# Engine orders redrawn around the first chunk of an embedding-pair tower on one core

**Profile.** One profiled execution on the slowest core, in us unless ns is written; L12 is line 12 of the kernel. 1 busy time (PEld: TensorE's weight loads), 2 busy tenths in 40 slices (PEclk: granted clock), 3 DMA queues, 4 the chain that ended last, 5 costly groups with the idle time before them and its releaser, 6 DMA issues. The chain is left out here.

```text
span 67.5 us, 1038 instructions
## 1 busy us (share of the span) xinstructions
PE 61.5 (91%) x330; PEld 34.2 (51%) x330; DVE 42.1 (62%) x119; ACT 32.2 (48%) x76; POOL 39.5 (59%) x46
## 2 busy tenths in 40 slices
PE   3998799999999999919998989999999999999960
PEld 1322122322233233504327846678888998996930
DVE  1002598899999469990999999838963054321320
ACT  0703999989999765495211212113255642010600
POOL 6078778678688688687687788687688600000000
PEclk9999999999999999999999999999999999999999
DMA  0989999999999999999999992111101010000000
GB/s 0 210 279 349 363 391 420 387 376 389 374 395 398 380 374 385 393 377 374 358 384 375 361 298 60 19 33 35 19 19 39 19 19 0 0 0 0 0 0 1
DMA packets 6762, 14.60 MB, mean 216 GB/s; under 512 B 1891, under 2 KB 2534, under 8 KB 6758
## 3 DMA queue, kind: packets, MB, share of 16 engines
q1 hardware_dynamic: 5046, 13.21, 53.6%
q0 software_dynamic: 1280, 1.31, 7.1%
q10 hardware_dynamic: 432, 0.03, 0.4%
HBM read 14.55 MB, written 0.00 MB: 216 GB/s over the span
## 5 line engine op out<-in xcount | busy, mean ns | idle before, releaser
L257 POOL DMA_INDIRECT rows_b<-in_big_table,idx x40 | 38.4, 959 | 13.6 <-issue 11.9
L656 PE MATMUL bank<-z_t,w_s 128*128 128x256 f32 (+2 forms) x112 | 24.0, 357 | 1.7 <-ACT z_t L303 1.7
L406 DVE TENSOR_REDUCE parts<-table 128x20 f32<-128x1280 f32 (+2 forms) x15 | 20.2, 1347 | 2.6 <-DMA table<-in_small_tables 2.5
L617 PE MATMUL bank<-filler 128*128 128x512 bf16 x63 | 19.4, 421 | 1.1 <-DVE filler L371 1.1
L656 PEld LDWEIGHTS bank<-z_t,w_s 128*128 128x128 f32 x112 | 16.9, 190 | 4.7 <-issue 3.6
L271 ACT ACTIVATE onehot<-bank 128x1024 bf16<-128x1024 f32 (+1 forms) x15 | 14.0, 1015 | 2.8 <-PE bank L601 2.8
L617 PEld LDWEIGHTS bank<-filler 128*128 128x128 bf16 x63 | 5.0, 104 | 8.8 <-issue 6.2
L303 ACT COPY z_t<-bank 128x256 f32<-128x256 f32 (+1 forms) x8 | 3.2, 395 | 9.6 <-PE bank L652 9.6
L710 PE MATMUL bank<-w_s,h 128*128 128x256 f32 x32 | 7.6, 381 | 0.0
L430 DVE TENSOR_TENSOR masked<-bank,col_mask 128x512 bf16<-128x512 f32 (+1 forms) x8 | 5.5, 686 | 3.2 <-PE bank L628 1.6
L443 DVE TENSOR_TENSOR z<-s 128x128 f32<-128x128 f32 (+11 forms) x23 | 6.0, 273 | 1.8 <-ACT s L285 1.6
(11 more groups left out here) (34 smaller groups left out, 30.9 us busy)
## 6 DMA issues: line engine op xcount, KB each, us to landing
table<-in_small_tables SPq DMA_DIRECT2D x9, 640.0 KB, 13.0
w_s<-in_w SPq DMA_DIRECT2D x11, 256.0 KB, 14.3
table<-in_small_tables SPq DMA_DIRECT2D x5, 512.0 KB, 7.5
rows_b<-in_big_table,idx POOLq DMA_INDIRECT x40, 5.5
w_s<-in_w SPq DMA_DIRECT2D x1, 512.0 KB
ids_s<-in_ids_rep SPq DMA_DIRECT2D x3, 128.0 KB, 6.7
table<-in_small_tables SPq DMA_DIRECT2D x1, 320.0 KB, 16.8
tail<-in_tail_rows SPq DMA_DIRECT2D x1, 256.0 KB, 12.3
```

The source lines that it names most:

```text
L257: nc.gpsimd.indirect_dma_start(rows_b[:, t, f, :], None, big_tables[f], bass.IndirectOffsetOnAxis(ap=idx[:, i:i + 1], axis=0)).then_inc(ga ...
L406: nc.vector.tensor_reduce(parts[:, f:f + n, 0:c], src, AX.X, ALU.add).then_inc(rows_summed, 1)
L617: nc.tensor.matmul(into[:, :], filler[:, :], filler[:, :].unsqueeze(1).broadcast_to([P, B // P, P]), start=True, stop=True)
L656: w = nc.tensor.matmul(low[n][:, a:b], w1_s[:, slot(c, is_late), n * P:(n + 1) * P], z_t[:, c, a:b], start=c == 0, stop=last, skip_group_c ...
```

**Timings so far.**

- median of 3 runs: 68.98 us (68.75 to 69.34)
- profiled execution: time, span: 69.45 us, 67.5 us
- PE (TensorE matmul) busy: 61.5 us, 91% of the span
- DVE (VectorE) busy: 42.1 us, 62%
- ACT (ScalarE) busy: 32.2 us, 48%
- POOL (GpSimd) busy: 39.5 us, 59%
- granted TensorE clock: 0.999
- HBM read: 14.55 MB

**Computes.**

```python
e = jnp.stack([tbl_f[ids[:, f]] for f in range(39)], axis=1)   # 512 x 39 x 64
s = jnp.sum(e, axis=-1)                                         # 512 x 39
z = s[:, _ROW] * s[:, _COL]                                     # 741 pairs, i < j
h = jnp.concatenate([z, dense_ctx], axis=1)                     # 512 x 757
h = jnp.maximum(h @ W_top1 + b_top1, 0.0)                       # 512 x 512
h = jnp.maximum(h @ W_top2 + b_top2, 0.0)                       # 512 x 256
return h @ W_top3                                               # 512 x 1
```

**Patch.** It draws the orders of three engines anew and keeps the arithmetic; one semaphore (`pairs_made`) replaces four. On ScalarE one-hots and masks alternate from group 2 on, the copies of the first turned chunks stand ahead of the gathered sums of tile 1, and these go into two parts around the copies of sums 4 and 5. On VectorE the pairs among gathered sums, and those of the front groups with gathered sums, are made for tile 0 and tile 1 apart (`bigs_among`, `big_front`), where one operation made both. The cross pairs of groups 1 to 3 come ahead of the reduces of table 4, and the output steps (`finish`) go between the last gathered sums. On TensorE the second early chunk is turned and multiplied tile by tile (12 turns instead of 11), the late half of chunk 1 comes between the two, spreads and picks stand in another order, and 57 fillers take the place of 63.

```diff
             onehots(0)
             onehots(1)
-            onehots(2)
+            make_onehot(2, 0)
             make_mask(0)
-            onehots(3)
+            make_onehot(2, 1)
             make_mask(1)
+            make_onehot(3, 0)
+            make_mask(2)
+            make_onehot(3, 1)
             copy_sums(0)
-            make_mask(2)
+            make_mask(3)
+            make_onehot(4, 0)
             copy_dense()
-            onehots(4)
+            make_onehot(4, 1)
+            copy_sums(1)
             make_onehot(5, 0)
-            copy_sums(1)
+            make_mask(4)
             make_onehot(5, 1)
+            make_mask(5)
             make_onehot(6, 0)
-            make_mask(3)
+            copy_sums(2)
             make_onehot(6, 1)
-            make_mask(4)
-            copy_sums(2)
             make_onehot(7, 0)
-            make_mask(5)
             copy_sums(3)
             make_mask(6)
+            copy_turned(0, z_t[:, 0, :], B)
+            make_mask(7)
+            copy_turned(1, z_t[:, 1, 0:P], P)
+            copy_sums(4)
             sum_big(1, 0, 1)
-            make_mask(7)
-            copy_turned(0, z_t[:, 0, :], B)
-            sum_big(1, 1, 4)
-            copy_sums(4)
-            copy_turned(1, z_t[:, 1, 0:2 * P], 2 * P)
-            copy_turned(2, z_t[:, 2, 0:2 * P], 2 * P)
             copy_sums(5)
-            copy_turned(3, z_t[:, 1, 2 * P:B], 2 * P)
-            copy_turned(4, z_t[:, 3, 0:2 * P], 2 * P)
+            sum_big(1, 1, len(STEPS))
+            copy_turned(2, z_t[:, 1, 2 * P:B], 2 * P)
+            copy_turned(3, z_t[:, 1, P:2 * P], P)
+            copy_turned(4, z_t[:, 2, 0:2 * P], 2 * P)
             copy_sums(6)
-            copy_turned(5, z_t[:, 2, 2 * P:B], 2 * P)
+            copy_turned(5, z_t[:, 3, 0:2 * P], 2 * P)
             copy_sums(7)
             copy_turned(6, z_t[:, 4, 0:2 * P], 2 * P)
-            copy_turned(7, z_t[:, 5, 0:2 * P], 2 * P)
-            for n in range(0, 2):
-                relu1(0, n, 0, 2 * P)
-            copy_tile(8, 2, 3, 6)
-            for n in range(2, NB1):
-                relu1(0, n, 0, 2 * P)
-            for n in range(NB1):
-                relu1(1, n, 2 * P, 3 * P)
-            copy_tile(9, 3, 3, 5)
-            copy_tile(10, 3, 5, 6)
-            for n in range(NB1):
-                relu1(2, n, 3 * P, 4 * P)
+            copy_turned(7, z_t[:, 2, 2 * P:B], 2 * P)
+            copy_turned(8, z_t[:, 5, 0:2 * P], 2 * P)
+            relu1(0, 0, 0, 2 * P)
+            relu1(0, 1, 0, 2 * P)
+            copy_tile(9, 2, 3, 6)
+            relu1(0, 2, 0, 2 * P)
+            relu1(0, 3, 0, 2 * P)
+            relu1(1, 0, 2 * P, 3 * P)
+            relu1(1, 1, 2 * P, 3 * P)
+            relu1(1, 2, 2 * P, 3 * P)
+            relu1(1, 3, 2 * P, 3 * P)
+            copy_tile(10, 3, 3, 5)
+            copy_tile(11, 3, 5, 6)
+            relu1(2, 0, 3 * P, 4 * P)
+            relu1(2, 1, 3 * P, 4 * P)
+            relu1(2, 2, 3 * P, 4 * P)
+            relu1(2, 3, 3 * P, 4 * P)
...
+            WITHIN = {5: (4, 6), 6: (6, 7)}
...
+            def big_front(t):
+                dve.wait_ge(big_summed[t], 1)
+                dve.wait_ge(s_copied, FRONT)
+                outer(slice(t, t + 1), early["big", "front"], NS, NBIG, 0, groups[FRONT][0]).then_inc(pairs_made, 1)
+            def bigs_among(t):
+                dve.wait_ge(big_summed[t], 1)
+                outer(slice(t, t + 1), early["mid"], NS + FIVE, NBIG - FIVE, NS, FIVE)
+                diagonals(slice(t, t + 1), early, ("fives",), NS, FIVE, 2).then_inc(pairs_made, 1)
+            def early_group(g):
                 f0, n = groups[g]
-                return outer(EARLY, early["big", g], NS, NBIG, f0, n)
+                for t in (0, 1):
+                    dve.wait_ge(big_summed[t], 1)
+                cross(EARLY, early, g)
+                if g in WITHIN:
+                    within(EARLY, early, *WITHIN[g])
+                outer(EARLY, early["big", g], NS, NBIG, f0, n).then_inc(pairs_made, 1)
+            def late_group(g):
+                i = cross(LATE, late, g)
+                if g in WITHIN:
+                    i = within(LATE, late, *WITHIN[g])
+                i.then_inc(pairs_made, 1)
...
+            def all_steps(t):
+                dve.wait_ge(big_summed[t], 1)
+                for k in range(len(STEPS)):
+                    i = pair_step(t, k)
+                i.then_inc(pairs_made, 1)
+            def last_step(k):
+                dve.wait_ge(step_summed, k + 1)
+                pair_step(TILES - 1, k).then_inc(pairs_made, 1)
...
             sum_rows(3, 1)
+            split_mid(3)
             mask_picked(2)
-            split_mid(3)
-            cross(ALL, early, 1)
             split_low(3)
             sum_big(0)
+            cross(ALL, early, 1)
             mask_picked(3)
             cross(ALL, early, 2)
+            cross(ALL, early, 3)
+            within(ALL, early, 0, FRONT).then_inc(pairs_made, 1)
             sum_rows(4, 0)
-            cross(ALL, early, 3)
-            within(ALL, early, 0, FRONT).then_inc(early_rows, 1)
             sum_rows(4, 1)
             split_mid(4)
+            bigs_among(0)
             split_low(4)
             sum_rows(5, 0)
+            big_front(0)
             mask_picked(4)
             sum_rows(5, 1)
             split_mid(5)
-            dve.wait_ge(big_summed[0], 1)
-            dve.wait_ge(big_summed[1], 1)
-            outer(EARLY, early["big", "front"], NS, NBIG, 0, groups[FRONT][0]).then_inc(early_rows, 1)
+            late_group(4)
             split_low(5)
-            outer(EARLY, early["mid"], NS + FIVE, NBIG - FIVE, NS, FIVE)
-            diagonals(EARLY, early, ("fives",), NS, FIVE, 2)
-            cross(EARLY, early, 4)
-            big_early(4).then_inc(early_rows, 1)
+            sum_rows(6, 0)
             mask_picked(5)
-            sum_rows(6, 0)
-            cross(LATE, late, 4)
+            late_group(5)
+            big_front(1)
             sum_rows(6, 1)
-            cross(LATE, late, 5)
-            within(LATE, late, 4, 6).then_inc(late_rows, 1)
+            bigs_among(1)
             split_mid(6)
-            cross(EARLY, early, 5)
-            within(EARLY, early, 4, 6)
-            big_early(5).then_inc(early_rows, 1)
+            early_group(4)
             split_low(6)
+            early_group(5)
+            mask_picked(6)
             sum_rows(7, 0)
-            mask_picked(6)
             split_mid(7)
             split_low(7)
-            cross(LATE, late, 6)
-            within(LATE, late, 6, 7).then_inc(late_rows, 1)
-            cross(EARLY, early, 6)
-            within(EARLY, early, 6, 7)
-            big_early(6).then_inc(early_rows, 1)
+            early_group(6)
+            late_group(6)
             mask_picked(7)
-            cross(EARLY, early, 7)
-            big_early(7).then_inc(early_rows, 1)
-            cross(LATE, late, 7)
+            late_group(7)
+            early_group(7)
+            split_b2()
             sum_big(2)
-            dve.wait_ge(big_summed[2], 1)
-            for k in range(len(STEPS)):
-                i = pair_step(2, k)
-            i.then_inc(third_rows, 1)
-            split_b2()
-            for k in range(len(STEPS)):
-                sum_step(k)
-                dve.wait_ge(step_summed, k + 1)
-                i = pair_step(TILES - 1, k)
-                if k % 2:
-                    i.then_inc(last_rows, 1)
-            for t in range(TILES):
-                finish(t)
+            all_steps(2)
+            sum_step(0)
+            last_step(0)
+            sum_step(1)
+            last_step(1)
+            finish(0)
+            sum_step(2)
+            last_step(2)
+            finish(1)
+            sum_step(3)
+            last_step(3)
+            finish(2)
+            finish(3)
...
                     layer1(n, 0, False, 0, B)
 
-            def layer1_early(c, h, copied):
-                pe.wait_ge(w1_in[slot(c, False)], 16)
+            def layer1_chunk(c, is_late, h, t0, t1, copied, done=False):
+                pe.wait_ge(w1_in[slot(c, is_late)], 16)
                 pe.wait_ge(z_copied, copied)
                 for n in HALF[h]:
-                    layer1(n, c, False, 0, 2 * P, last=c == NCH - 1)
...
             spread(0)
             fill(3)
             spread_rows(1, 0)
-            fill(2)
+            fill(3)
             spread_rows(1, 1)
-            fill(2)
+            fill(3)
             spread_rows(2, 0)
-            fill(2)
+            fill(3)
             spread_rows(2, 1)
             fill(1)
             spread_cols(0)
+            fill(1)
             spread_rows(3, 0)
-            fill(2)
+            fill(1)
+            spread_cols(1)
+            pick(0)
+            fill(1)
             spread_rows(3, 1)
             fill(1)
-            pick(0)
-            spread_cols(1)
-            fill(4)
-            add_up(0)
-            fill(2)
             spread_cols(2)
```

(178 more changed lines are left out.)

**After the run.** Change in run time: +5.4%.

The changed kernel took 72.75 us (median of 4 runs, 72.44 to 73.67) against 68.87 us before (median of 4); the ratio is 1.0535, with a 95% interval of 1.0455 to 1.0615. It is slower by 3.9 us, and outside the range that was forecast.

A forecast was written before the change was run, and what follows sets the result against it. From 41 us TensorE was taken to bound the kernel, its tail moving with the last sums. Last mask 0.5 to 1 us later, less 0.2 for a turn: plus 0.3 to 0.8, taken as plus 0.2; 69.2 us, range 67.7 to 70.5.

The forecast's parts named there:

- Layer 1 starts at 27 us: Opening: chunk 0's copy moves ahead of five gathered sums, third pick and mask come sooner; layer 1 about 3 us earlier.
- The sum: End of kernel: last mask 0.5 to 1 us later, less 0.2 for a turn, plus 0.3 to 0.8; taken plus 0.2.
- The middle gives the gain back: Between layer 1's start and the last sums: VectorE feeds TensorE, pairs wait, last mask 0.5 to 1 us after 43.81.
- leans long: Whole estimate: the rough chain of latencies was thought too long, so plus 0.3 to 0.8 us was taken as plus 0.2.
- TensorE's lack of work: Middle, between 33 and 46 us: TensorE was expected to idle some 3 to 4 us.
- VectorE's idles are partly filled: VectorE: its idles of 1.59 and 1.54 us were to be partly filled, while all table reduces of about 1.4 us stay.
- pairs made by tile cost 0.6 us more in small operations: VectorE: making pairs by tile was to add about 0.6 us of small operations.
- The strongest way to slower: Middle: waiting for ScalarE's late gathered sums holds VectorE and both halves of late chunk 1; time ends at 70.5 us.

**Why the prediction was wrong.**

The forecast was 69.2 us (67.7 to 70.5), nearly no change: an opening that gains, and a middle that gives it back. The kernel took 72.75 us, 3.9 us more than before.

**The main cause is in two parts, and both come with TensorE having too little to do.** First, the new order of the middle (pairs made by tile, late pairs of groups 4 and 5 ahead of the early ones, sums of group 5 used straight behind their mask) costs 2 us. Where the granted clock was 1.00 throughout, the span was 68.9 us after and 66.5 to 67.4 before. With the new opening kept, three fillers put into a gap of 0.70 us in it and the old middle put back behind it, the kernel took 68.44 us, 0.9922 times the time before (0.9889 to 0.9956), with spans of 66.5 to 66.9. With the same opening and the new middle, spans at full clock were 68.6 to 68.9. From the start of layer 1 to the last add-up, TensorE's idle time and fillers took 4.29 us with the new middle and 1.37 us with the old one; 3.36 us of that lay in one stretch (33.77 to 38.09 us), where the next work in its list, the late half of chunk 1, waits for the pairs of group 5.

Second, TensorE's mean clock was under 1.00 in eight of ten runs, and the span was 0.9 us (mean clock 0.976) to 4.8 us (0.907) longer in these than at 1.00; in the four runs behind the 72.75 us it was 0.9 to 2.1 us. In the two traces of the changed kernel, the clock stood at half for 6.8 us of the opening. The two parts hang together. With the three fillers put into the 0.70 us gap of the changed kernel, the clock stayed at 1.00 in six of ten runs and was 0.976 in the rest; with that same opening and the old middle it stayed at 1.00 in all twelve. In a trace with the gap filled and all gathered sums ahead of the copy of sums 5, the clock fell at 37.9 us, behind the stretch in which the new middle leaves TensorE waiting.

Point by point:

- *Layer 1 starts at 27 us, 3 us sooner, as the copy of chunk 0 no longer stands behind gathered sums.* It started at 30.29 (30.39 before). The copy did stop waiting for gathered rows; it waited 2.51 us for the turn instead, since TensorE's list ran at half clock from 22.1 to 28.9 us. With three fillers in the gap it started at 28.05. A further limit shows in two other traces: with this opening and the old middle, layer 1 waited 0.73 us for its weights and began at 28.29, and with the new middle and all gathered sums of tile 1 ahead of the copy of sums 5 it waited 1.08 us for them and began at 27.99.
- *The clock.* The sum had no term for it. That is the first step that failed. In the stretch from 18.8 to 22.2 us the change cuts the fillers from nine to four, and it leaves TensorE idle for 0.70 us there. That thinning such fillers can cost was shown without the new order: the kernel before, with nine fillers taken out of this stretch, took 71.05 to 71.31 us in the three runs where the clock fell and 68.55 us in the one where it did not. Which feature of the stretch decides, the idle gap or the thin fillers, was not separated. The number of fillers in the whole kernel does not decide alone: the kernel with the new opening and the old middle has 55, fewer than the 63 before and the 57 after, and kept its clock.
- *The Trainium skill, "TensorE: Matmul & The Clock Gate", Part 1,* says that the clock gate has a full and a half setting, is set by how busy TensorE has been, and judges this over a window that does not start anew with a kernel, so that the point of a change varies by run. The traces agree with the two settings and with the change from run to run: whole stretches stand at 1.00 or 0.50, and the same kernel had a mean of 1.00, 0.976, 0.952 or 0.907. That the window runs on is shown by no run here.
- *The middle gives the gain back: the last mask comes 0.5 to 1 us later, shaded to plus 0.2 us in all, because the chain of latencies "leans long".* The way was right, the term too small: at full clock the last mask came at 45.30, 1.5 us later than the 43.81 before, and 2.5 us later than the 42.77 of the new opening with the old middle; in the kernel after, with its fall of the clock, at 47.65. This mis-sized term, with its shading, is the second failed step. TensorE's lack of work came out about as forecast, if fillers are counted as idle time: 3 to 4 us of idle time between 33 and 46 us were expected, and the kernel after idled 2.1 us there and ran fillers for 1.6 (before: 0.5 us idle, no fillers). But at full clock there were only 2.3 us of earlier start to set against that, not 3, and the shading to plus 0.2 us went the wrong way.
- *VectorE's idles are partly filled, and pairs made by tile cost 0.6 us more in small operations.* The idles of 1.59 and 1.54 us became 1.45 and 1.19, and others came behind them. With the gap filled, VectorE waited 2.91 us from the reduce of table 4 to the last mask, against 1.03 with the old middle; without its waits it took 0.3 us longer, not 0.6. Of the 2.91 us, 0.55 is a hand-off taken directly: the pairs with sums 5 come straight behind their mask, where the old middle had a reduce of 1.4 us in between. 0.64 us went to gathered sums. The other 1.72 us (0.38, 0.71 and 0.63) ended, by the timelines, with a pick or an add-up that stood behind layer-1 matmuls in TensorE's list; the add-up of group 6 began at 43.59 us, though VectorE had gone on from its mask at 42.3.
- *The strongest way to slower: ScalarE's late gathered sums begin 2.5 us later than before, hold VectorE and the late chunk 1, and the time ends at 70.5 us.* They began at 36.35 us with the gap filled, 3.2 us later than the last of them before, and at 38.59 in the kernel after. They did hold VectorE for 0.64 us, but with them moved ahead of the copy of sums 5 the span at full clock fell by 0 to 0.4 us only, from 68.6-68.9 to 68.5-68.6. So this wait explains little of the middle's 2 us.

What the middle's 2 us owe to each single move (pairs by tile, reduces first, the late half of chunk 1 taken up early, three blocks of layer 1 ahead of the pick of group 4) was not tried.

**What to carry to other kernels.**

A filler is work for the clock, and where it stands matters, not only how many there are: when orders are redrawn, look at each stretch for idle time and thinned fillers, and read the granted clock by stretch, over several runs, before comparing times, since a fall comes in some runs only. Between a producer and a consumer that meet over two other engines, leave a long independent operation; taking the consumer up directly cost a round trip of 0.55 us here. In the list of the engine that sets the pace, look at what stands next: here it was TensorE's late half of chunk 1, which needs the newest pairs, and 3.4 us passed in waits and fillers. That is read from the timelines; no run moved it alone. An engine that starts early gains only if what feeds it next also comes early, so move the opening and the middle in separate steps: here the first alone, with its gap filled, was 0.8% faster, and both together 5% slower.

**What had not been expected of the hardware.**

One idle gap of 0.70 us among thin fillers stood ahead of 6.8 us at the half clock, while the kernel before idled 1.45 us at 28.9 us in its profile and kept 1.00. The clock fell at two different places of the same order: at 22.1 us in the kernel after, and at 37.9 or 39.4 us in kernels with more fillers early on, behind a stretch in which TensorE waited for pairs. The fillers that kept the clock in the opening did not protect it there.
